# The product with v2 moved from the projections into attention, and scores kept in two PSUM banks

## The chip, the cores and the metric

The kernel runs on all 8 cores of one Trainium2 chip, each core on its own two sequences of the batch, with no exchange between cores. The metric is the device time in microseconds (us) of the slowest core. One core has five engines that run their own instruction streams in order and meet by semaphores: TensorE (PE in the rows; PEld is its weight load), VectorE (DVE), ScalarE (ACT), GpSimd (POOL), and SyncE (SP), which here only issues DMAs.

## The reference

A layer norm, then attention over blocks and a gated feed-forward on the same normalised input; both are added to the input.

```python
xn = layernorm(x)                        # x: 16 x 2048 x 1024, two sequences a core
Q, K, V = xn @ Wq.T + bq, xn @ Wk.T + bk, xn @ Wv.T + bv       # 16 heads of 64
low  = mean32(Q) @ mean32(K).T * SCALE   # 32-row blocks, 64 x 64 a head pair unit
keep = the 1024 highest entries of low - row_max, the three diagonals first
# kept blocks: exact scores and exp against the row's own maximum over kept blocks
# other blocks: exp(low) * 32 times the block mean of V
attn = (hi_out * hi_corr + low_out * low_corr) / (hi_norm * hi_corr + low_norm * low_corr + 1e-6)
r   = sigmoid((mu_r * xn + (1 - mu_r) * prev(xn)) @ W_r)
k   = square(relu((mu_k * xn + (1 - mu_k) * prev(xn)) @ W_k))
out = x + attn + r * (k @ W_v)           # this k @ W_v is "the product with v2"
```

## The kernel before

A core holds T = 4096 tokens of C = 1024 channels. The first phase is a row of numbered groups g, each eight matmuls of 512 columns that add up in one of four PSUM banks pG0 to pG3. Groups 0 to 127 make q and k. From g = 128 (`N1A`) each round Q of 512 tokens has 32 groups: v, k2, r, v2, eight of each. ScalarE and VectorE mix the inputs of k2 and r (`prev`, `mix`, into xk and xr), square the relu of k2 into kact, and take the sigmoid of r into rt; VectorE multiplies a v2 group by rt into gt (L1110), GpSimd adds the residual (L479), and SP stores the sum to part_sc. Beside it VectorE searches the threshold of the kept blocks (`search_a`, `search_b`).

Attention has 64 quarters (m or G): for each of 8 head pairs and 2 sequences (a unit u), four quarters of 512 query tokens. A quarter is 32 slots j: 2 heads by 16 key tiles. In each slot TensorE does `scores` (512 columns, L733, into a bank of pG), in the odd slots one maxima job `phase_a` of the quarter two further on (two matmuls, L715, into one of two double banks pX0, pX1, `slot_free`), in slot 12 the transpose of the row maxima (`maxima`, L724, which also takes a pX slot), and `av` of three slots before (four matmuls of 65 columns, L745, into pG3); at the end of a head four more with la (L753). ScalarE takes the exponential of each scores bank into aT (L901), copies the finished sums (`copy_o`, L887), and the low term's exponential before slot 28 (`low_exp`, L880). VectorE reduces each maxima job (`block_max`, L1000), takes `row_max`, `copy_m` and `recip`. GpSimd makes the maxima's rounding, the bias rows of rhs from the broadcast maxima mb (L494), lt, the division, and adds the partial sum xp (L526). SP stores the maxima to m_dram and loads them back broadcast as mb (`spread_m`).

No scheduler decides anything: the order on each engine is the order of the code. The first sixteen maxima jobs run one ahead of each of the groups from `FIRST_A` = 368 on, the next sixteen alone behind the last group. VectorE's program has, for each such group g: the reduction of job g - FIRST_A - 1, then `wait_ge(s_g, g + 1)` (group g done), then the group's evacuation. At `FIRST_A` TensorE waits for the loads of q and k of the first unit and the indicator rows, which can start when xnT, whose memory they take, is no longer read.

```python
                if n >= 3:
                    e.wait_ge(s_e, n - 2)       # scores n: exponential n - 3 is done
                ...
                e.matmul(pG[n % 3][:, :], lhs[u % 2][h][:, k * 128:(k + 1) * 128],
```

## Time and profile before

| | us |
|---|---|
| runs shown | 2163.37 and 2270.29, median 2216.83 |
| the profiled execution's own time | 2162.36 |
| span of its slowest core (core 4) | 2160.5 |
| spans of the eight cores | 2149.5 to 2160.5 |

The span goes from the first to the last instruction of a core; the rows are of core 4. The granted clock of TensorE was 0.983 to 0.987 of full speed on all cores. Busy time of an engine is the time in which any of its instructions ran; matmuls overlap, so a "mean" is longer than the distance of two starts.

### The profile page before, as it was taken

The numbers are of one execution on the slowest core, as the hardware profiler recorded it, in microseconds if no ns is written. First come the engines' busy times: TensorE is split into PE (matmuls) and PEld (weight loads), VectorE is DVE, ScalarE is ACT, GpSimd is POOL, SyncE is SP. The second block draws the span as 40 slices with busy tenths as digits, with TensorE's granted clock in tenths as the row PEclk, the third lists the DMA queues.
The fourth block names the chain that finished last, engine by engine and source line by source line (L and its number), as shares of the span: only waits on it lengthen the run. The fifth ranks groups of instructions, "written<-read, shape, count | busy, mean of one in ns | idle before, by whom it ended". The sixth has DMA issues, their size and how long they took to land.

```text
span 2160.5 us, 55432 instructions; the slowest of 8 cores (2149.5 to 2160.5 us)
## 1 busy us (share of the span) xinstructions
PE 1975.7 (91%) x16558; PEld 1056.8 (49%) x16558; DVE 1643.7 (76%) x1981; ACT 1460.3 (68%) x2755; POOL 570.9 (26%) x745
## 2 busy tenths in 40 slices
PE   0788998999999978999999999999999999999997
PEld 0344544444444433555555555555555555555555
DVE  2555334676774448999999999999999999999992
ACT  1344443332333321988889899999999989899998
POOL 1000000111111112333333333333333333333323
PEclk9999999999999998999999999999999999999999
DMA  9567224322222243121221221221221221221211
GB/s 173 141 176 180 73 69 106 98 98 89 83 79 90 72 124 96 34 67 38 56 66 45 52 66 44 53 66 36 60 66 43 54 66 41 56 66 34 63 36 36
DMA packets 165002, 161.42 MB, mean 75 GB/s; under 512 B 46836, under 2 KB 143220, under 8 KB 164212
## 3 DMA queue, kind: packets, MB, share of 16 engines
q1 hardware_dynamic: 154020, 131.14, 21.6%
q0 software_dynamic: 10704, 26.74, 6.2%
q8 instruction: 153, 2.51, 0.5%
q14 instruction: 125, 1.02, 0.2%
HBM read 111.17 MB, written 59.00 MB: 79 GB/s over the span
## 4 chain that ended last, share of the span: by engine, by line
PE 64%; DVE 14%; DMA 9%; issue 8%; POOL 2%; ACT 1%; SPq 1%; DVEq 0%; POOLq 0%; ACTq 0%
PE pX L715 16%; PE pG L733 15%; DVE bm L1000 11%; PE pG L745 8%; PE pG L663 8%; PE pG L688 5%; PE pG L682 4%; PE pG L695 4%; DMA xtile<-x 2%; PE pG L675 2%; DMA q_sc<-qst 2%; DMA k_sc<-qst 2%; DMA v_sc<-vst 1%; PE pG L753 1%; POOL gt L479 1%
## 5 line engine op out<-in xcount | busy, mean ns | idle before, releaser
L1000 DVE TENSOR_REDUCE bm<-pX 128x2 f32<-128x1024 f32 x1024 | 1201.3, 1218 | 104.3 <-PE pX L715 65.5
L901 ACT ACTIVATE aT<-pG 128x512 bf16<-128x512 f32 x2048 | 1119.5, 600 | 120.7 <-PE pG L745 84.6
L733 PE MATMUL pG<-rhs,lhs 128*128 128x512 bf16 x2048 | 747.9, 380 | 8.1 <-ACT aT L901 5.1
L745 PEld LDWEIGHTS pG<-vt,aT 128*128 128x128 bf16 x8192 | 480.0, 98 | 389.8 <-issue 72.3
L715 PE MATMUL pX<-lhs,rhs 128*128 128x512 bf16 x2048 | 615.1, 382 | 43.8 <-DVE mrow L1018 27.3
L745 PE MATMUL pG<-vt,aT 128*128 128x65 bf16 x8192 | 584.6, 194 | 13.1 <-ACT osum L887 4.4
L715 PEld LDWEIGHTS pX<-lhs,rhs 128*128 128x128 bf16 x2048 | 191.2, 97 | 164.3 <-issue 77.7
L494 POOL TENSOR_TENSOR rhs<-mb,bneg 64x512 bf16<-64x512 bf16 x128 | 132.7, 1037 | 459.8 <-DMA mb<-m_dram 401.5
L733 PEld LDWEIGHTS pG<-rhs,lhs 128*128 128x128 bf16 x2048 | 199.3, 97 | 26.0 <-issue 8.8
L827 ACT ACTIVATE tmp<-xnT,mu1m_mur 128x512 f32<-128x512 bf16 (+1 forms) x64 | 45.8, 718 | 215.7 <-DVE xr L961 205.9
L479 POOL TENSOR_TENSOR gt<-gt,xres 128x1024 f32<-128x1024 f32 x32 | 75.8, 2375 | 412.1 <-DVE gt L1110 391.2
L663 PE MATMUL pG<-xnT,Wq 128*128 128x512 bf16 x512 | 119.7, 391 | 39.9 <-DVE xnT L939 34.4
L663 PE MATMUL pG<-xnT,Wk 128*128 128x512 bf16 x512 | 118.6, 389 | 5.2 <-ACT qst L850 5.2
L682 PE MATMUL pG<-xk,Wk 128*128 128x512 bf16 x512 | 114.6, 383 | 5.1 <-DVE vst L1096 5.1
L688 PE MATMUL pG<-Wr,xr 128*128 128x512 bf16 x512 | 115.1, 382 | 0.0
L695 PE MATMUL pG<-Wv,kact 128*128 128x512 bf16 x512 | 114.0, 379 | 0.0
L675 PE MATMUL pG<-Wv,xnT 128*128 128x512 bf16 x512 | 113.1, 379 | 0.0
L850 ACT ACTIVATE qst<-pG,bcol_k 128x512 bf16<-128x512 f32 x64 | 43.4, 687 | 87.8 <-PE pG L663 51.6
L663 PEld LDWEIGHTS pG<-xnT,Wq 128*128 128x128 bf16 x512 | 50.2, 100 | 99.3 <-issue 46.4
L850 ACT ACTIVATE qst<-pG,bcol_q 128x512 bf16<-128x512 f32 x64 | 43.6, 686 | 74.5 <-PE pG L663 62.3
L1096 DVE TENSOR_TENSOR vst<-pG,bvb 128x512 bf16<-128x512 f32 x64 | 43.9, 689 | 60.9 <-PE pG L675 31.4
L552 POOL TENSOR_SCALAR m<-mq 128x8 bf16<-128x8 f32 x64 | 14.8, 231 | 278.2 <-DVE mq L1010 250.6
(91 smaller groups left out, 1493.8 us busy)
## 6 DMA issues: line engine op xcount, KB each, us to landing
xres<-x SPq DMA_DIRECT2D x32, 512.0 KB, 5.8
part_sc<-gt SPq DMA_DIRECT2D x32, 512.0 KB, 3.7
xp<-part_sc SPq DMA_DIRECT2D x64, 256.0 KB, 3.0
out<-stage SPq DMA_DIRECT2D x64, 256.0 KB, 2.2
xtile<-x POOLq DMA_DIRECT2D x27, 512.0 KB, 4.9
v_sc<-vst SPq DMA_DIRECT2D x32, 260.0 KB, 2.2
vt<-v_sc SPq DMA_DIRECT2D x16, 520.0 KB, 4.8
q_sc<-qst SPq DMA_DIRECT2D x64, 128.0 KB, 2.4
```

The lines of the kernel that those rows point to most:

```text
L479: e.tensor_tensor(gt[n % 2][:, :], gt[n % 2][:, :], xres[n % 2][:, :], ALU.add).then_inc(s_pa, 1)
L494: e.tensor_tensor(rhs[u % 2][h][o:o + 64, qq * 512:(qq + 1) * 512].rearrange("k (q r) -> k q r", r=32), mb[G % 2][o:o + 64, :].rearrange(" ...
L663: m = e.matmul(bank, W[tag][:, cc * C + d * 128:cc * C + (d + 1) * 128], xnT[:, cc * T + Q * QT:cc * T + (Q + 1) * QT], start=(cc == 0), s ...
L675: m = e.matmul(bank, xnT[:, cc * T + t0:cc * T + t0 + 128], W["v"][:, cc * C + half * 512:cc * C + (half + 1) * 512], start=(cc == 0), sto ...
L682: m = e.matmul(bank, W["k2"][:, cc * C + d * 128:cc * C + (d + 1) * 128], xk[:, cc * QT:(cc + 1) * QT], start=(cc == 0), stop=(cc == 7))
L688: m = e.matmul(bank, xr[:, cc * QT + tt * 128:cc * QT + (tt + 1) * 128], W["r"][:, cc * C + half * 512:cc * C + (half + 1) * 512], start=( ...
L695: m = e.matmul(bank, kact[:, cc * QT + tt * 128:cc * QT + (tt + 1) * 128], W["v2"][:, cc * C + half * 512:cc * C + (half + 1) * 512], star ...
L715: m = e.matmul(pX[sl][:, h * 512:(h + 1) * 512], rhs[u % 2][h][:, t * 128:(t + 1) * 128], lhs[u % 2][h][:, k4 * 512:(k4 + 1) * 512], start ...
L733: e.matmul(pG[n % 3][:, :], lhs[u % 2][h][:, k * 128:(k + 1) * 128], rhs[u % 2][h][:, qq * 512:(qq + 1) * 512], start=True, stop=True).the ...
L745: m = e.matmul(pO[:, t * 128:t * 128 + 65], aT[n % NAT][:, t * 128:(t + 1) * 128], vt[u % 2][:, k * 130 + h * 65:k * 130 + h * 65 + 65], s ...
L901: e.activation(aT[n % NAT][:, :], pG[n % 3][:, :], AF.Exp, scale=0.125).then_inc(s_e, 1)
L1000: e.tensor_reduce(bm[G % 2].rearrange("p (h x) -> p h x", h=2)[:, :, x:x + 1], pX[n % 2].rearrange("p (h k) -> p h k", h=2), axis=AX.X, op ...
```

## The change

The v2 groups leave the first phase, which now has 320 groups: v of round 0, then rounds of v (of the next round), k2, r. kact and rt go to DRAM (ka_sc, r_sc; 1 MB each a round), with rt ordered by head pair. Each quarter of attention loads the whole kact of its 512 tokens (kac, 128x4096 bf16, 1 MB) and its pair's 128 channels of rt (rtq, 128 KB), a quarter ahead. TensorE does the product of the quarter's tokens with the pair's 128 channels of v2 as 32 matmuls of 128 columns into bank pG2 (`product_v2`), three in each even slot from 2 to 20 and two in slot 22. VectorE multiplies by rtq in slot 26 (`gate`), and GpSimd adds that to xp, which is now loaded from x itself, ahead of the last addition. Scores alternate between pG0 and pG1. xk and xr have two buffers, the mixes are spread over other groups. `FIRST_A` is 304, with two prologue jobs ahead of each of the last sixteen groups, the transpose of quarter 0 among them, and one job left behind them.

```diff
-N1 = 384
+N1 = 320
 HAT_Q, HAT_K, HAT_V, LOW, LOWT = 86, 88, 92, 96, 98
 SEARCH0, SEARCH_STEP, N_SEARCH = 104, 6, 31
 SEL = SEARCH0 + SEARCH_STEP * N_SEARCH
-FIRST_A = 368
+XNT_FREE = 296
+FIRST_A = 304
...
+def group_at(g):
+    if g < N1A + 8:
+        return "v", 0, g - N1A
+    Q, r = divmod(g - N1A - 8, 24)
+    if Q == 7:
+        return ("k2", "r")[r // 8], 7, r % 8
+    return ("v", "k2", "r")[r // 8], Q + (r < 8), r % 8
...
+def v2_at(j):
+    if j % 2 == 1 or not 2 <= j <= 22:
+        return range(0)
+    first = 3 * (j // 2 - 1)
+    return range(first, min(first + 3, 32))
...
+            def load_v2(m):
+                (p, sq), Q, i = kq(m // 4), chunk_of(m), m % 2
+                if m >= 2:
+                    e.wait_ge(s_V, m - 1)
+                for half in range(2):
+                    e.wait_ge(s_kao[half], 16 * (Q + 1))
+                e.dma_start(kac[i][:, :], ka_sc[Q]).then_inc(s_ka2[i], 16)
+                if m >= 2:
+                    e.wait_ge(s_gv, m - 1)
+                e.wait_ge(s_ro, 16 * (Q + 1))
+                e.dma_start(rtq[i][:, :], r_sc[Q][:, p * 512:(p + 1) * 512]).then_inc(s_rt[i], 16)
...
+                if kind == "k2" and i % 4 == 3:
+                    half = i // 4
+                    e.wait_ge(s_ka, 8 * Q + i + 1)
+                    e.dma_start(ka_sc[Q][:, half * 2048:(half + 1) * 2048],
+                                kact[:, half * 2048:(half + 1) * 2048]).then_inc(s_kao[half], 16)
+                if kind == "r" and i == 7 and Q < 7:
+                    e.wait_ge(s_r, 8 * Q + 8)
+                    e.dma_start(r_sc[Q], rt[:, :]).then_inc(s_ro, 16)
...
                 load_xp(m)
                 if qq == 0 and u + 1 < 16:
                     load_qk(u + 1)
+                if m + 1 < NG:
+                    load_v2(m + 1)
...
                 e.wait_ge(s_sc, 2 * m + 2)
-                e.wait_ge(s_xp[i], 16 * (m // 2 + 1))
+                e.tensor_tensor(xp[i][:, :], xp[i][:, :], gv[i][:, :], ALU.add).then_inc(s_gx, 1)
...
-                if n >= 3:
-                    e.wait_ge(s_e, n - 2)
+                if n >= 2:
+                    e.wait_ge(s_e, n - 1)
                 if n % 16 == 0:
                     e.wait_ge(s_bias, 2 * m_ + h + 1)
-                e.matmul(pG[n % 3][:, :], lhs[u % 2][h][:, k * 128:(k + 1) * 128],
+                e.matmul(pG[n % 2][:, :], lhs[u % 2][h][:, k * 128:(k + 1) * 128],
...
+            def product_v2(m_, i):
+                t, cc, p = i // 8, i % 8, kq(m_ // 4)[0]
+                if i == 0:
+                    e.wait_ge(s_ka2[m_ % 2], 16 * (m_ // 2 + 1))
+                    if m_ >= 1:
+                        e.wait_ge(s_gv, m_)
+                m = e.matmul(pV[:, t * 128:(t + 1) * 128],
+                             kac[m_ % 2][:, cc * QT + t * 128:cc * QT + (t + 1) * 128],
+                             W["v2"][:, cc * C + p * 128:cc * C + (p + 1) * 128],
+                             start=(i == 0), stop=(i == 31))
+                if i == 31:
+                    m.then_inc(s_V, 1)
...
-                    phase_a(0, g - FIRST_A)
+                    prologue(2 * (g - FIRST_A))
+                    prologue(2 * (g - FIRST_A) + 1)
                 group(g)
-            for i in range(16):
-                if i == 8:
-                    maxima(0)
-                phase_a(1, i)
+            prologue(32)
...
+                    for i in v2_at(j):
+                        product_v2(m_, i)
...
+            def gate(m_):
+                i = m_ % 2
+                e.wait_ge(s_V, m_ + 1)
+                e.wait_ge(s_rt[i], 16 * (m_ // 2 + 1))
+                if m_ >= 2:
+                    e.wait_ge(s_gx, m_ - 1)
+                e.tensor_tensor(gv[i][:, :], pV[:, :], rtq[i][:, :], ALU.mult).then_inc(s_gv, 1)
...
+                if g > FIRST_A:
+                    prologue(2 * (g - FIRST_A - 1))
+                    prologue(2 * (g - FIRST_A - 1) + 1)
                 e.wait_ge(s_g, g + 1)
...
+                    if j == AT_GATE:
+                        gate(m_)
```

TensorE in an even and an odd slot of quarter 0 (slots 2 and 3). L733 or L763 are scores, L715 or L745 the maxima job, L745 or L775 the products with v, L794 the product with v2. Before:

```order
L733 MATMUL pG0<-rhs00,lhs00 128x512 [waits s_e]
L745 MATMUL pG3<-vt0,aT3 128x65 [waits s_e]
L745 MATMUL pG3<-vt0,aT3 128x65 x3
L753 MATMUL pG3<-vhp,la1 128x65 [waits s_la]
L753 MATMUL pG3<-vhp,la1 128x65 x3
L733 MATMUL pG1<-rhs00,lhs00 128x512 [waits s_e]
L715 MATMUL pX0<-lhs10,rhs10 128x512 [waits s_Jc]
L715 MATMUL pX0<-lhs11,rhs11 128x512
L745 MATMUL pG3<-vt0,aT4 128x65 [waits s_e,s_OE]
L745 MATMUL pG3<-vt0,aT4 128x65 x3
L733 MATMUL pG2<-rhs00,lhs00 128x512 [waits s_e]
```

After:

```order
L763 MATMUL pG0<-rhs00,lhs00 128x512 [waits s_e]
L775 MATMUL pG3<-vt0,aT3 128x65 [waits s_e]
L775 MATMUL pG3<-vt0,aT3 128x65 x3
L783 MATMUL pG3<-vhp,la1 128x65 [waits s_la]
L783 MATMUL pG3<-vhp,la1 128x65 x3
L794 MATMUL pG2<-Wv2,kac0 128x128 [waits s_ka20,s_gv]
L794 MATMUL pG2<-Wv2,kac0 128x128 x2
L763 MATMUL pG1<-rhs00,lhs00 128x512 [waits s_e]
L745 MATMUL pX0<-lhs10,rhs10 128x512 [waits s_Jc]
L745 MATMUL pX0<-lhs11,rhs11 128x512
L775 MATMUL pG3<-vt0,aT4 128x65 [waits s_e,s_OE]
L775 MATMUL pG3<-vt0,aT4 128x65 x3
```

The product stands between the even and the odd slot's scores, and pG2 is its own.

VectorE in the last groups of the first phase, where bm is the result of a maxima job's reduction, s_J says that its matmuls are done and s_g that a group is. Before (v2 groups):

```order
L1000 TENSOR_REDUCE bm0<-pX1 128x2 [waits s_g,s_J]
L1110 TENSOR_TENSOR gt0<-pG0,rt 128x512 [waits s_g,s_r,s_part0]
L1000 TENSOR_REDUCE bm0<-pX0 128x2 [waits s_J]
L1110 TENSOR_TENSOR gt0<-pG1,rt 128x512 [waits s_g,s_r]
L1000 TENSOR_REDUCE bm0<-pX1 128x2 [waits s_J]
```

After (k2 groups):

```order
L1180 TENSOR_TENSOR kact<-rl0 128x512 [waits s_g,s_rl,s_kao1]
L1056 TENSOR_REDUCE bm0<-pX0 128x2 [waits s_J]
L1056 TENSOR_REDUCE bm0<-pX1 128x2 [waits s_J]
L1180 TENSOR_TENSOR kact<-rl1 128x512 [waits s_g,s_rl]
L1056 TENSOR_REDUCE bm0<-pX0 128x2 [waits s_J]
```

Two reductions, one for each pX slot, now stand between the evacuations, each behind the wait for a group.

SP at the first quarter of a unit, where all the loads meet. Before:

```order
L339 DMA xp0<-part_sc 128x4x128 [waits s_add]
L314 DMA rhs00<-q_sc 64x2048 [waits s_S]
L314 DMA lhs00<-k_sc 64x2048
L314 DMA rhs01<-q_sc 64x2048
L314 DMA lhs01<-k_sc 64x2048
L327 DMA m_dram<-mrow1 8x128 [waits s_Jc]
L332 DMA mb1<-m_dram 64x512 [waits s_lt,s_mw]
```

After:

```order
L371 DMA xp0<-x 128x4x128 [waits s_add]
L346 DMA rhs00<-q_sc 64x2048 [waits s_S]
L346 DMA lhs00<-k_sc 64x2048
L346 DMA rhs01<-q_sc 64x2048
L346 DMA lhs01<-k_sc 64x2048
L380 DMA kac1<-ka_sc 128x4096 [waits s_V,s_kao0,s_kao1]
L384 DMA rtq1<-r_sc 128x512 [waits s_gv,s_ro]
L359 DMA m_dram<-mrow1 8x128 [waits s_Jc]
L364 DMA mb1<-m_dram 64x512 [waits s_lt,s_mw]
```

The two loads for the product go ahead of the maxima's store.

## Rows read from the trace of the kernel before

**Rows 1.** The page, busy us (share of the span) and instructions of each engine.

```profile
PE 1975.7 (91%) x16558; PEld 1056.8 (49%) x16558; DVE 1643.7 (76%) x1981; ACT 1460.3 (68%) x2755; POOL 570.9 (26%) x745
```

**Rows 2.** Stretches: us, busy time and count by engine, granted clock, DMA share, GB/s.

```profile
661.00:787.00 126.00, 121.78 (x556) 54.34 (x554) 57.88 (x94) 45.17 (x74) 22.63 (x10) 0.99 0.28 91
787.00:798.00 11.00, 0.09 (x2) 0.12 (x2) 0.59 (x2) 0.60 (x1) 0.00 (x0) 0.69 0.84 153
798.00:835.00 37.00, 36.77 (x161) 15.68 (x161) 22.58 (x22) 4.78 (x8) 7.04 (x3) 0.96 0.19 65
835.00:856.40 21.40, 14.99 (x34) 2.61 (x35) 19.45 (x19) 2.21 (x3) 6.28 (x8) 0.59 0.51 118
856.40:2115.00 1258.60, 1203.37 (x12436) 690.90 (x12434) 1176.43 (x1177) 1135.75 (x2228) 452.41 (x646) 1.00 0.21 52
```

**Rows 3.** Timeline of TensorE, slots 4 to 6: start us, duration us, instruction.

```profile
1207.37 0.38 PE L733 MATMUL pG<-rhs,lhs 128*128 128x512 bf16 x1
...
1207.70 0.38 PE L733 MATMUL pG<-rhs,lhs 128*128 128x512 bf16 x1
...
1208.47 0.38 PE L733 MATMUL pG<-rhs,lhs 128*128 128x512 bf16 x1
```

**Rows 4.** The same, slot 2 and the wait in slot 3.

```profile
1205.56 0.38 PE L733 MATMUL pG<-rhs,lhs 128*128 128x512 bf16 x1
...
1207.24 0.28 PE L745 MATMUL pG<-vt,aT 128*128 128x65 bf16 x4 [0.20 <-ACT osum L887]
```

**Rows 5.** The maxima of slots 11 and 13 on TensorE, and VectorE beside them.

```profile
1211.23 0.59 PE L715 MATMUL pX<-lhs,rhs 128*128 128x512 bf16 x2
...
1213.45 0.59 PE L715 MATMUL pX<-lhs,rhs 128*128 128x512 bf16 x2 [0.43 <-DVE mrow L1018]
...
1212.13 1.17 DVE L1000 TENSOR_REDUCE bm<-pX 128x2 f32<-128x1024 f32 x1
...
1214.15 3.49 DVE L1000 TENSOR_REDUCE bm<-pX 128x2 f32<-128x1024 f32 x3 [0.73 <-PE pX L715]
```

**Rows 6.** Exponentials on ScalarE; last row: scores that waited for one, without maxima.

```profile
1207.90 3.29 ACT L901 ACTIVATE aT<-pG 128x512 bf16<-128x512 f32 x6 [0.31 <-PE pG L745]
...
2119.39 3.04 ACT L901 ACTIVATE aT<-pG 128x512 bf16<-128x512 f32 x6 [0.33 <-PE pG L745]
...
2120.14 0.38 PE L733 MATMUL pG<-rhs,lhs 128*128 128x512 bf16 x1
```

**Rows 7.** Groups of instructions: count, busy us, mean ns, idle before (page; 1010 to 2140).

```profile
L1096 DVE TENSOR_TENSOR vst<-pG,bvb 128x512 bf16<-128x512 f32 x64 | 43.9, 689 | 60.9 <-PE pG L675 31.4
...
L526 POOL TENSOR_TENSOR stage<-stage,xp 128x512 f32<-128x512 f32 x57 | 72.2, 1267 | 11.9 <-POOL stage L519 11.9
```

**Rows 8.** The last mix (chain of waits), and the first maxima job (timeline).

```profile
782.00 0.76 DVE xr L961
...
797.92 1.01 PE L715 MATMUL pX<-lhs,rhs 128*128 128x512 bf16 x2 [10.91 <-DMA lhs<-k_sc]
```

**Rows 9.** Timeline: the end of a k2 group and its square; a group of r and a reduction.

```profile
786.63 0.38 PE L682 MATMUL pG<-xk,Wk 128*128 128x512 bf16 x1
...
787.86 0.42 DVE L1103 TENSOR_TENSOR kact<-rl 128x512 bf16<-128x512 bf16 x1 [0.70 <-ACT rl L861]
...
802.17 1.89 PE L688 MATMUL pG<-Wr,xr 128*128 128x512 bf16 x8
...
804.24 1.23 DVE L1000 TENSOR_REDUCE bm<-pX 128x2 f32<-128x1024 f32 x1 [0.93 <-PE pG L688]
```

**Rows 10.** 64 matmuls of 128 columns (timeline); weight loads of attention (page).

```profile
251.75 3.74 PE L612 MATMUL pX<-bneg,Wq 128*128 128x128 bf16 x64
...
L745 PEld LDWEIGHTS pG<-vt,aT 128*128 128x128 bf16 x8192 | 480.0, 98 | 389.8 <-issue 72.3
```

**Rows 11.** Start of a unit, 1265 to 1283: GB/s in 40 slices; GpSimd's bias.

```profile
GB/s 0 0 0 251 318 92 246 92 258 351 140 213 215 209 264 228 228 182 100 109 18 18 5 0 36 11 84 50 0 43 118 118 161 213 272 261 125 29 8 0
...
1279.86 2.15 POOL L494 TENSOR_TENSOR rhs<-mb,bneg 64x512 bf16<-64x512 bf16 x2 [4.71 <-DVE bm L1000]
```

More of the change, by code:

```diff
@@ L42 @@
 NAT = 6
-AT_M, AT_OUT = 12, 10
+AT_M, AT_OUT, AT_GATE = 12, 10, 26
 def tile_at(g):
@@ L164, in build_program @@
         hx.close()
-        xres = [sb(f"xres{i}", [128, C], F32, h1) for i in range(2)]
+        xk1 = sb("xk1", [128, 8 * QT], BF, h1)
         tmp = [sb(f"tmp{i}", [128, QT], F32, h1) for i in range(2)]
@@ L254, in build_program @@
         s_r = sem("s_r")
-        s_gt = sem("s_gt")
-        s_xr = [sem(f"s_xr{i}") for i in range(2)]
-        s_pa = sem("s_pa")
-        s_part = [sem(f"s_part{i}") for i in range(2)]
+        s_kao = [sem(f"s_kao{i}") for i in range(2)]
+        s_ro = sem("s_ro")
+        s_ka2 = [sem(f"s_ka2{i}") for i in range(2)]
+        s_rt = [sem(f"s_rt{i}") for i in range(2)]
+        s_V = sem("s_V")
+        s_gv = sem("s_gv")
+        s_gx = sem("s_gx")
         s_E = sem("s_E")
@@ L396, in sync_prog @@
                     load_qk(0)
+                    for h in range(2):
+                        e.dma_start(lhs[1][h][64 - 64 * h:128 - 64 * h, :], c_eall).then_inc(s_E, 16)
+                    e.wait_ge(s_hc, 6)
                     e.wait_ge(s_lay, 4 * 16)
@@ L474, in prefill @@
                 e.wait_ge(s_pre, 2 * u + 2)
-            for n in range(32):
-                e.wait_ge(s_gt, 2 * n + 2)
-                e.wait_ge(s_xr[n % 2], 16 * (n // 2 + 1))
-                e.tensor_tensor(gt[n % 2][:, :], gt[n % 2][:, :], xres[n % 2][:, :], ALU.add).then_inc(s_pa, 1)
-                if n == 27:
-                    prefill(0)
+            prefill(0)
             def bias(G):
```

233 lines of the change are left out of this document (113 added, 120 removed).

## The prediction

> **What bounds the kernel now.** I read the page's busy table first: TensorE shows 91% [rows 1], the most of any engine, but that is an average over stages. So next the table of busy time by stretch [rows 2]. It gives two stages: projections up to 798 us, a short mixed stretch to 856 us in which the first maxima of attention start, and then attention, 64 quarters of 32 slots. From 856.4 to 2115 us 62 quarters pass, so one takes 1258.6 / 62 = 20.3 us.
>
> Inside a quarter the timeline of TensorE [rows 3] shows what a pair of slots costs: scores at 1207.37, next scores at 1207.70, and scores of the next pair of slots at 1208.47: 1.10 us, with one maxima job and two products of the weights in it. The reader should see that the starts follow without a gap; a scores matmul "lasts" 0.38 us but the next starts 0.22 us later. Sixteen pairs are 17.6 us. The other 2.7 us are stops. In slots 2 and 3 the four small matmuls with la and a wait for ScalarE's copy of the sums make the pair 1207.37 - 1205.56 = 1.8 us here and 1.68 as a rule (the same in slots 18 and 19) [rows 4]. In slots 12 and 13 the transpose of the maxima takes one of the two pX slots, so that the next maxima wait for a whole VectorE reduction: from 1211.23 to 1213.45, 2.2 us instead of 1.1 [rows 5]. VectorE's reductions follow each other by (3.49 - 1.23) / 2 = 1.13 us [rows 5], hardly slower than TensorE's 1.10. TensorE and VectorE bound attention together; ScalarE is behind them, its exponentials can follow by (3.04 - 0.60) / 5 = 0.49 us [rows 6], under 16 us for 32.
>
> **Removed: 64 product groups from the projections.** One group is eight matmuls of 512 columns at 0.216 us, 1.73 us, and these stretches are TensorE's (121.8 busy of 126 us [rows 2]). 64 x 1.73 = 110.5 us go. Their gate on VectorE (0.69 us [rows 7]), the residual on GpSimd and the partial sums' stores lay beside TensorE and give nothing. VectorE's remaining work is squeezed into 24 groups instead of 32 per round, which may cost TensorE some evacuation waits, while v's stores no longer queue behind the partial sums' stores: I take 0, from -10 to +15.
>
> **The wait ahead of the first maxima** is 11 us now [rows 2]: the loads begin when xnT is free. After the change eight groups (13.8 us) instead of four cover them, but half a megabyte of kact goes ahead on the same queue, and VectorE comes later to the last mix. From the last mix (ended at 782.76) to the first maxima at 797.92 it is 15 us at present [rows 8]; with 2 us for kact's store and 2 us of lateness it is 19, less 13.8: 5 us. Gain 6.
>
> **The mixed stretch changes its shape, and this is the first loss.** Now one maxima job goes ahead of each of 16 groups, and sixteen more follow alone: 798 to 856.4, 58.4 us. Afterwards two go ahead of each group, which fills both pX slots. VectorE's order (second piece of the order) is decisive: it takes the two reductions of a group only behind its wait for the group before. The row at 804.24 shows that wait: the reduction begins 0.1 us after the group that began at 802.17 and took 1.89 ended [rows 9]. Then TensorE cannot put out the next pair of jobs while its group is being waited for: group, reductions and jobs go one after the other. From the end of a group of r: reduction at +0.13, second at +1.26, its end at +2.48, second job at +2.63 (reduction's end to matmul 0.15 [rows 5]), group at +3.06, its end at +4.95. In a group of k2 the square comes between, done 1.27 us after the group (787.01 to 788.28 [rows 9]), so the period is 6.0 us. 8 x 6.0 + 7 x 4.95 + 4.7 at the ends = 87.5 us at full clock. TensorE works under half of that. Between 835 and 856 us, where it also worked in short bursts, the granted clock was 0.59 [rows 2], that is mostly the lower of its two levels; with all matmuls at that level the periods are 8.15 and 7.1 us and the sum 122.5. I take the middle, 105: 105 - 58.4 = +46.5 (bounds +29 and +64).
>
> The Trainium skill bears on this ("TensorE: Matmul & The Clock Gate", "Why this matters for your kernels"): idle gaps between bursts bring the clock back to half. By it alone the stretch is nearer to 122 than to 87.5 us, 17 us more in the sum than I take.
>
> **Added: 32 matmuls of 128 columns a quarter.** No row of the present attention shows them; the nearest are the 64 of 128x128 by 128 columns in the projections, 3.74 us for 64, 0.056 us each [rows 10]. The upper bound is that each also pays its weight load in full, 98 ns [rows 10]; against it, the four 65-column products that begin at 1207.24 leave room for the next scores at 1207.37, 0.03 us each with a weight load each [rows 3, 4]. I take 0.056: three per even slot, so a pair with them is 1.10 + 0.17 = 1.27 us.
>
> **Scores in two banks: the second loss.** Scores n now wait for exponential n-2 instead of n-3. The loop can be read off: scores 1207.37 to 1207.75, exponential starts 1207.90 (0.15 later), takes 0.60, and where scores really wait for an exponential they start 0.14 us behind its end (2119.39 + 0.60 to 2120.14) [rows 3, 6]. 0.38 + 0.15 + 0.60 + 0.14 = 1.27 us for two slots. So every pair costs 1.27, with product or without, where a pair now needs 1.10 to 1.13: even with the product placed elsewhere, its time would be lost.
>
> The quarter: 13 ordinary pairs x 1.27 = 16.5. The pairs (2,3) and (18,19) stay at 1.67, since the product runs inside the wait for the copy: 3.3. The pair (12,13) stays near 2.15: there too the product is hidden. ScalarE's low exponential at slot 28 (0.5 us) now has no spare bank behind it: +0.2. Sum 22.2, with 0.1 of scatter 22.3 us, +2.0 on 62 quarters = +124. The last two have no maxima and now run at ScalarE's 0.49 a slot, some 17.6 us; the loop makes them 20.9: +6.6.
>
> The gate on VectorE reads 512 columns of PSUM like the vst row, 0.69 us [rows 7]. It is hidden, since reductions at 1.13 under a pair of 1.27 leave 2 us a quarter; without that cover it would cost 64 x 0.65 = 42 us. GpSimd's further addition, about 1.3 us as its present one [rows 7], falls into its idle time: it waits 4.7 us for the bias even in a prefill quarter [rows 11]; only the last one shows, +2.
>
> **The loads.** Each quarter reads 1 MB of kact more, 64 MB in all, issued at the quarter's start ahead of the maxima's store and broadcast on SP (third piece of the order). In three of four quarters they are through before the maxima are. In the fourth they meet the 1 MB of q and k. There the present loads run at some 220 GB/s [rows 11], so 2.4 MB need 11 to 13 us from about 1 us on, and the maxima's store, due at 10 us, comes some 3 us late; the bias has about as much in hand. I take +5 us in all, bounds 0 and 64.
>
> **Sum**, against the profiled execution's own 2162.4 us (span 2160.5 and 1.9 around it): 2162.4 - 110.5 - 6 + 46.5 + 124 + 6.6 + 2 + 5 = 2230 us, 3.1% more. The median shown, 2216.8, is the middle of 2163.4 and 2270.3; my number is for executions like the lower one, and the comparison is with 2163.
>
> **Rivals.** (a) The bank loop does not bind, and only the product's columns count. Then 8 pairs cost 1.27, 5 cost 1.13, three keep 5.5: 21.4 us a quarter, +65 instead of +124, last two unchanged; with the mixed stretch at full clock 2162 - 116.5 + 29 + 68 + 7 = 2150 us, not slower. It decides if a pair without product stays under about 1.15. The rows of the loop speak against it. Faster by 2% needs a quarter under 20.8 besides; I see no row for it. (b) The loads delay the maxima's broadcast: the bias, then the low term's exponential, come about 4 us late in every fourth quarter, 16 x 4 = 64 instead of 5: 2289 us. For it: the queue is first in, first out; against it: 4.7 us of GpSimd's wait. (c) The product's weights are not hidden: 0.098 instead of 0.056 us, 64 x 24 unhidden x 0.042 = 65 us: 2295.
>
> The Trainium skill ("TensorE: Matmul & The Clock Gate", "Back-to-back issue gap") gives 81 ns as the sustained spacing of 128-column matmuls with a weight load each, an estimate of +38 us, 2268; the trace's 0.056 us in such a stream disagrees, and I follow the trace. The page "Perfetto Trace Analysis" ("Matmuls") wants independent groups rotated through different banks; by that rule the third bank is worth something, as the loop says.
>
> **Chances.** Forecast (2182 to 2288, from full clock and 21.8 us a quarter to half clock and 22.7): 0.65; (a) 0.15; (b) 0.12; (c) 0.08. A measurement here tells 2% from no change: the border is at 2206 above and 2119 below. Of the forecast 0.12 lie below the border, of (a) 0.04 below 2119. So slower 0.73, same 0.23, faster 0.04. The range 2172 to 2290 leaves out most of (a) and the upper parts of (b) and (c).
>
> **What would show it.** A quarter of 22.2 to 22.4 us; in plain slots scores starting 0.14 us behind the exponential two before; a pair without product (slots 24 to 27) as long as one with it; the product's matmuls 0.056 us apart; VectorE idle ahead of reductions and the gate free; periods of 5 to 8 us between 304 and 319 and a clock below 1 there; attention starting at about 787 us. A quarter under 21.5 would refute the loop, one over 23 would point to (b) or (c), and a mixed stretch under 80 us would refute my reading of VectorE's order.

## The result, and the profile after

The changed kernel takes 2243.7 us in the median against 2215.0 us for the kernel before, measured beside it; the ratio is 1.036, with a 95% interval of 1.034 to 1.039. It is slower. Executions of a kernel come in two groups some per cent apart, in the upper of which the cores of one die run longer at a lower clock, and 2215.0 lies between the two groups, so the ratios here, which compare lower group with lower group, are not quotients of the medians, and the rows of e_early, whose profiled execution is of the upper group, are from a core of its other die.

The forecast of 2230 started from an execution of 2162.4 us. The profiled execution of the changed kernel took 2253.3 us, 90.9 more than that one; it is 9.6 us longer than the median, and 1.036 stands for some 79 us (an estimate: 0.0364 x 2162.4). Its slowest core is core 3 with 2251.5; the others lie between 2204.6 and 2249.5, a spread of 2% where it was 0.5%. The busy table of the page, which answers to [rows 1]:

```profile
PE 2045.9 (91%) x18094; PEld 1205.0 (54%) x18094; DVE 1670.2 (74%) x1981; ACT 1505.4 (67%) x2755; POOL 576.1 (26%) x777
```

TensorE's share is 91% as before, so this table does not tell what happened. The table by stretch does. First six rounds of the kernel before (core 4), then seven rounds and the mixed stretch of the kernel after (core 3); columns as in [rows 2]:

```profile
404.30:759.20 354.90, 339.73 (x1613) 154.92 (x1612) 220.75 (x369) 117.92 (x192) 58.80 (x25) 1.00 0.28 91
```

```profile
362.20:657.30 295.10, 294.79 (x1427) 136.83 (x1426) 210.98 (x373) 139.99 (x222) 3.82 (x2) 1.00 0.21 78
663.60:762.70 99.10, 60.87 (x193) 19.42 (x194) 39.26 (x41) 11.13 (x19) 3.94 (x7) 0.83 0.14 42
```

A round went from 59.15 to 42.2 us. That is 17.0 us less, of which eight groups of 1.73 are only 13.8: TensorE was idle for 15.2 us in six rounds before and is for 0.3 us in seven now. What it waited for stands in the groups of instructions of the same six rounds, kernel before (last columns: idle time before them and what ended it):

```profile
L682 PE MATMUL pG<-xk,Wk 128*128 128x512 bf16 x384 | 86.3, 384 | 5.1 <-DVE vst L1096 5.1
...
L650 PE MATMUL pX<-cnt,rmb_all 128*128 128x16 f32 x44 | 7.2, 238 | 10.1 <-DVE cnt L985 10.1
```

All of it ended with VectorE: its counts of the threshold search (10.1 us), and its work ahead of the k2 groups (5.1 us).

The whole difference by stretches, core 4 before and core 3 after:

| stretch | before, us | after, us | difference |
|---|---|---|---|
| start to the first maxima job | 797.9 | 663.6 | -134.3 |
| first maxima job to the first scores | 58.4 | 99.1 | +40.7 |
| quarters 0 to 61 | 1260.0 | 1435.5 | +175.5 |
| last two quarters and the end | 44.3 | 53.3 | +9.0 |

**A plain quarter.** The timeline of TensorE in plain slots (core 3), which answers to [rows 3]; L763 is scores, L794 the product:

```profile
1301.82 0.38 PE L763 MATMUL pG<-rhs,lhs 128*128 128x512 bf16 x1
...
1302.16 0.33 PE L794 MATMUL pG<-Wv,kac 128*128 128x128 bf16 x3
...
1302.33 0.38 PE L763 MATMUL pG<-rhs,lhs 128*128 128x512 bf16 x1
...
1303.09 0.38 PE L763 MATMUL pG<-rhs,lhs 128*128 128x512 bf16 x1
...
1303.60 0.38 PE L763 MATMUL pG<-rhs,lhs 128*128 128x512 bf16 x1
```

A pair takes 1303.60 - 1302.33 = 1.27 us, 1.10 in [rows 3]. The exponential that the last of these scores waits for, from ScalarE's timeline:

```profile
1302.35 1.10 ACT L957 ACTIVATE aT<-pG 128x512 bf16<-128x512 f32 x2 [0.17 <-PE pG L775]
```

It ends at 1303.45, and the scores start 0.15 us behind. Over the whole of attention the lower half of these distances lies at 0.143 to 0.145 us, and the median quarter (here and below the sum of the medians of its 32 distances between scores) is 22.39 us instead of 20.17. VectorE has time left now; its timeline around the gate (L1086):

```profile
1312.11 5.13 DVE L1056 TENSOR_REDUCE bm<-pX 128x2 f32<-128x1024 f32 x4 [0.38 <-PE pX L745]
...
1317.15 0.68 DVE L1086 TENSOR_TENSOR gv<-pG,rtq 128x512 f32<-128x512 f32 x1
```

A reduction of four jobs is 5.13 us, 1.28 each: it follows TensorE's jobs, ends with one and waits 0.38 for the next, where three followed each other by 1.13 in [rows 5]. The gate fits between.

**The mean quarter is longer than the median one**: 23.15 us on core 3, and the excess stands at the start of a unit, in the one quarter of four that also loads q and k. There the mean is 24.57, in the next quarter 22.91, in the other two 22.53. The timeline at the start of unit 1 shows the sequence (SP's queue, GpSimd, ScalarE and TensorE in order of time, other rows left out):

```profile
867.81 0.29 SPq L359 DMA_DIRECT2D m_dram<-mrow  x1
...
873.63 1.08 SPq L364 DMA_DIRECT2D mb<-m_dram  x2
...
877.53 2.15 POOL L529 TENSOR_TENSOR rhs<-mb,bneg 64x512 bf16<-64x512 bf16 x2 [9.03 <-DMA mb<-m_dram]
...
881.01 0.63 ACT L936 ACTIVATE la<-lt 128x512 bf16<-128x512 f32 x1 [2.93 <-POOL lt L538]
...
882.27 0.59 PE L763 MATMUL pG<-rhs,lhs 128*128 128x512 bf16 x1 [3.12 <-ACT aT L957]
...
894.34 0.29 SPq L359 DMA_DIRECT2D m_dram<-mrow  x1
...
895.75 1.08 SPq L364 DMA_DIRECT2D mb<-m_dram  x2
```

The maxima's store, 2 KB, is issued at 867.81, and SP can issue the load behind it only when it has landed: 5.8 us later. A quarter later it is 1.4 us (894.34 to 895.75). In the trace the two loads for the product, issued at 861.85 and 862.41, landed at 872.87 and 873.40, and SP went on at 873.63: the store was through when they were. The bias comes late, then the low exponential; ScalarE waits for it for 2.93 us with the ordinary exponentials behind it, and TensorE's scores for 3.12 us. Behind that stop the scores "last" 0.59 instead of 0.38 us; the next two stretches show why:

```profile
879.00:882.20 3.20, 0.16 (x5) 0.03 (x1) 1.69 (x2) 1.19 (x3) 2.71 (x4) 0.98 0.20 42
882.20:885.90 3.70, 3.62 (x21) 1.84 (x22) 1.23 (x1) 2.33 (x5) 2.77 (x3) 0.56 0.00 0
```

For 3.7 us the granted clock is 0.56, near the lower of its levels. So a late broadcast costs a stop, and can cost a piece of attention at half the clock behind it. The clock did not fall each time: of the 15 unit starts at which q and k are loaded, 6 have such a fall in their first two quarters on core 3, and these 6 hold 28 of the 38 us that the loads cost there. Core 3 is the worst one: on the six cores whose scores are all in the trace the 62 quarters take 1408.8 to 1435.5 us, which is 12 to 39 us over 62 x 22.53, 25 on average.

**The mixed stretch**, timeline of TensorE and VectorE (core 3; L719 is a k2 group, L725 an r group, L745 maxima jobs, L1180 the square):

```profile
670.67 2.14 PE L745 MATMUL pX<-lhs,rhs 128*128 128x512 bf16 x4 [2.63 <-DVE bm L1056]
672.60 2.51 PE L719 MATMUL pG<-xk,Wk 128*128 128x512 bf16 x8
675.96 0.43 DVE L1180 TENSOR_TENSOR kact<-rl 128x512 bf16<-128x512 bf16 x1 [4.31 <-ACT rl L914]
677.67 2.15 PE L745 MATMUL pX<-lhs,rhs 128*128 128x512 bf16 x4 [2.56 <-DVE bm L1056]
...
746.95 0.59 PE L745 MATMUL pX<-lhs,rhs 128*128 128x512 bf16 x2 [0.54 <-DVE mrow L1074]
748.08 0.59 PE L745 MATMUL pX<-lhs,rhs 128*128 128x512 bf16 x2 [0.54 <-DVE bm L1056]
748.51 1.89 PE L725 MATMUL pG<-Wr,xr 128*128 128x512 bf16 x8
751.95 0.59 PE L745 MATMUL pX<-lhs,rhs 128*128 128x512 bf16 x2 [1.55 <-DVE bm L1056]
```

Group, square, reductions, jobs stand one after the other. A period is 7.0 us with a k2 group here (677.67 - 670.67), 7.3 on average; with an r group it is 5.0 us (751.95 - 746.95), all instructions at full speed. The granted clock fell to its lower level nine times between 660 and 725 us, where the k2 groups are, and not in the rest of the stretch.

### The profile page after: what moved, and what is told of

Same layout as the page of the kernel before. It is cut to its first block, busy times and chain, and to the rows that moved or that the text cites. A ratio compares the mean times of both kernels' runs of the same rounds, so it can differ in the third digit from the quotient of the medians.

```text
span 2251.5 us, 59016 instructions; the slowest of 8 cores (2204.6 to 2251.5 us)
## 1 busy us (share of the span) xinstructions
PE 2045.9 (91%) x18094; PEld 1205.0 (54%) x18094; DVE 1670.2 (74%) x1981; ACT 1505.4 (67%) x2755; POOL 576.1 (26%) x777
## 3 DMA queue, kind: packets, MB, share of 16 engines
q14 instruction: 129, 1.06, 0.2%
## 4 chain that ended last, share of the span: by engine, by line
PE 65%; DVE 11%; issue 11%; DMA 9%; ACT 2%; POOL 1%; SPq 0%; DVEq 0%; POOLq 0%; ACTq 0%
PE pG L763 16%; PE pX L745 14%; DVE bm L1056 9%; PE pG L700 8%; PE pG L775 7%; PE pG L719 5%; PE pG L712 5%; PE pG L725 4%; PE pG L794 3%; DMA m_dram<-mrow 2%; DMA xtile<-x 2%; DMA k_sc<-qst 2%; DMA q_sc<-qst 1%; DMA mb<-m_dram 1%; ACT aT L957 1%
## 5 line engine op out<-in xcount | busy, mean ns | idle before, releaser
L1056 DVE TENSOR_REDUCE bm<-pX 128x2 f32<-128x1024 f32 x1024 | 1244.4, 1225 | 200.4 <-PE pX L745 147.4
L957 ACT ACTIVATE aT<-pG 128x512 bf16<-128x512 f32 x2048 | 1143.9, 597 | 237.8 <-PE pG L775 192.8
L763 PE MATMUL pG<-rhs,lhs 128*128 128x512 bf16 x2048 | 779.3, 381 | 44.9 <-ACT aT L957 39.4
L775 PEld LDWEIGHTS pG<-vt,aT 128*128 128x128 bf16 x8192 | 504.0, 98 | 331.2 <-issue 60.2
L745 PE MATMUL pX<-lhs,rhs 128*128 128x512 bf16 x2048 | 618.4, 384 | 63.2 <-DVE bm L1056 35.1
L775 PE MATMUL pG<-vt,aT 128*128 128x65 bf16 x8192 | 586.5, 194 | 2.2 <-ACT osum L943 1.5
L745 PEld LDWEIGHTS pX<-lhs,rhs 128*128 128x128 bf16 x2048 | 189.7, 97 | 181.2 <-issue 109.5
L763 PEld LDWEIGHTS pG<-rhs,lhs 128*128 128x128 bf16 x2048 | 198.2, 97 | 87.8 <-issue 56.5
L794 PE MATMUL pG<-Wv,kac 128*128 128x128 bf16 x2048 | 230.9, 220 | 0.0
L511 POOL COPY rhs<-bneg 64x2048 bf16<-64x2048 bf16 x32 | 60.4, 1888 | 322.6 <-DVE xr L1017 318.8
L794 PEld LDWEIGHTS pG<-Wv,kac 128*128 128x128 bf16 x2048 | 124.2, 97 | 6.9
L719 PE MATMUL pG<-xk,Wk 128*128 128x512 bf16 x512 | 121.6, 396 | 0.0
L725 PE MATMUL pG<-Wr,xr 128*128 128x512 bf16 x512 | 114.4, 380 | 0.0
L920 ACT ACTIVATE rt<-pG 128x512 bf16<-128x512 f32 x64 | 38.1, 597 | 98.0 <-PE pG L725 97.9
L880 ACT ACTIVATE tmp<-xnT,mu1m_muk 128x512 f32<-128x512 bf16 (+1 forms) x64 | 45.3, 718 | 73.9 <-DVE xk L1017 73.9
```

The lines of the kernel that those rows point to most:

```text
L511: e.tensor_copy(rhs[u % 2][h][o:o + 64, :].rearrange("k (q r) -> k q r", r=32), bneg[o:o + 64, u * 64:(u + 1) * 64] .rearrange("k (q r) -> ...
L719: m = e.matmul(bank, W["k2"][:, cc * C + i * 128:cc * C + (i + 1) * 128], xk[Q % 2][:, cc * QT:(cc + 1) * QT], start=(cc == 0), stop=(cc = ...
L725: m = e.matmul(bank, xr[Q % 2][:, cc * QT + tt * 128:cc * QT + (tt + 1) * 128], W["r"][:, cc * C + half * 512:cc * C + (half + 1) * 512], ...
L745: m = e.matmul(pX[sl][:, h * 512:(h + 1) * 512], rhs[u % 2][h][:, t * 128:(t + 1) * 128], lhs[u % 2][h][:, k4 * 512:(k4 + 1) * 512], start ...
L763: e.matmul(pG[n % 2][:, :], lhs[u % 2][h][:, k * 128:(k + 1) * 128], rhs[u % 2][h][:, qq * 512:(qq + 1) * 512], start=True, stop=True).the ...
L775: m = e.matmul(pO[:, t * 128:t * 128 + 65], aT[n % NAT][:, t * 128:(t + 1) * 128], vt[u % 2][:, k * 130 + h * 65:k * 130 + h * 65 + 65], s ...
```

## The experiments

Ratios are to the kernel before, measured on the same chip. Quarters are the distances of scores' starts, on one core of the profiled execution.

| kernel | ratio (95%) | median quarter | mean quarter | first maxima to scores |
|---|---|---|---|---|
| before | 1 | 20.17 | 20.32 | 58.4 |
| after | 1.036 (1.034 to 1.039) | 22.39 | 23.15 | 99.1 |
| a_two_banks | 1.065 (1.052 to 1.077) | 22.35 | 22.45 | |
| b_no_product | 1.037 (1.029 to 1.046) | 22.35 | 22.7 | |
| c_three_banks | 1.001 (0.999 to 1.004) | 20.17 | 21.71 | |
| h_gaps | 1.019 (1.017 to 1.021) | 21.6 | 22.2 | |
| d_loads_behind | 1.027 (1.019 to 1.036) | 22.39 | 22.53 | 105 |
| e_early | 1.016 (1.009 to 1.024) | | 22.72 | 46.6 |
| f_both | 1.003 (1.001 to 1.004) | | 22.58 | 48.2 |
| g_before_early | 1.005 (1.003 to 1.006) | | | 67.4 |
| i_spread_early | 1.001 (0.999 to 1.003) | | | 52.7 |
| j_vt_early | 0.999 (0.998 to 1.001) | | | 53.4 |

### a_two_banks: the kernel before with two banks, nothing else

```diff
-                if n >= 3:
-                    e.wait_ge(s_e, n - 2)
+                if n >= 2:
+                    e.wait_ge(s_e, n - 1)
...
-                e.matmul(pG[n % 3][:, :], lhs[u % 2][h][:, k * 128:(k + 1) * 128],
+                e.matmul(pG[n % 2][:, :], lhs[u % 2][h][:, k * 128:(k + 1) * 128],
```

> The kernel before with one edit: scores alternate between two PSUM banks instead of three; everything else, the product with v2 in the projections too, stays. Theory (the loop of two banks: scores, exponential, scores cost 1.27 us for two slots): the plain pairs go from 1.10 to 1.27 us, the pair of slots 12 and 13 stays near 2.2, pairs 2/3 and 18/19 near 1.67, so a quarter takes about 22.2 us instead of 20.3 and the time is 2160 + 62 x 1.9 + 6 = 2285 us, a ratio of 1.05 to 1.06. Rival (the bank loop does not bind, only the product's columns count): quarters stay near 20.3 us and the ratio is under 1.01.

Measured: ratio 1.065, lowest execution 2300.7 us, median quarter 22.35 us. Scores two slots apart, with no product between, timeline of TensorE (core 6):

```profile
1321.42 0.38 PE L733 MATMUL pG<-rhs,lhs 128*128 128x512 bf16 x1
...
1322.69 0.38 PE L733 MATMUL pG<-rhs,lhs 128*128 128x512 bf16 x1
```

They start 1.27 us apart. 62 x 2.18 and 7.6 at the end are 143 us: going from three banks to two makes 2.18 of the 2.22 us that a plain quarter lost. Quarter and ratio came out a little above the 22.2 us and 1.05 to 1.06 expected.

### b_no_product: the kernel after without 30 of 32 product matmuls

```diff
             def product_v2(m_, i):
+                if i not in (0, 31):
+                    return
```

> The changed kernel with 30 of the 32 matmuls of the product with v2 left out in each quarter (the output's feed-forward part is then wrong); banks, gate, loads and order stay. Theory (the product runs in time that the two banks cost anyway): the median quarter stays within 0.1 us of 22.4 and the time within 0.7% of the changed kernel's, ratio to before 1.03 to 1.04. Rival (the product's 1.8 us a quarter are the loss): quarters fall to 20.6 to 21.2 us and the ratio to about 1.00.

Measured: ratio 1.037, the same as with the product, median quarter 22.35 us. Timeline of TensorE (core 4):

```profile
1302.32 0.38 PE L763 MATMUL pG<-rhs,lhs 128*128 128x512 bf16 x1
...
1303.59 0.38 PE L763 MATMUL pG<-rhs,lhs 128*128 128x512 bf16 x1
```

Taking 30 of the 32 matmuls away gives 0.04 us a quarter. With two banks the product's time is free on TensorE.

### c_three_banks and h_gaps: the third bank back, without and with the product's time

c_three_banks is the kernel after with the scores' wait and banks of before; product and gate are left out, so that pG2 is free, and the loads stay (they wait for their own landing two quarters before, and GpSimd's further addition takes another tile, since nothing of the product is there).

```diff
-                if n >= 2:
-                    e.wait_ge(s_e, n - 1)
+                if n >= 3:
+                    e.wait_ge(s_e, n - 2)
...
-                e.matmul(pG[n % 2][:, :], lhs[u % 2][h][:, k * 128:(k + 1) * 128],
+                e.matmul(pG[n % 3][:, :], lhs[u % 2][h][:, k * 128:(k + 1) * 128],
...
-                    for i in v2_at(j):
-                        product_v2(m_, i)
...
-                    if j == AT_GATE:
-                        gate(m_)
```

> The changed kernel with scores back in three PSUM banks, and without the product with v2 and its gate (the feed-forward part of the output is then wrong); the loads of kact and r and the extra addition on GpSimd stay. Theory (two banks cost the quarter its 2 us): the median quarter falls from 22.35, that of the kernel with two banks and 2 of 32 product matmuls, to 20.2 us; the loads still lengthen every fourth quarter, mean about 20.6; ratio to before about 0.97 to 0.98. Rival (the new loads, the gate or GpSimd's addition lengthen the quarter): the median stays above 21 us.

h_gaps adds to it, in eleven even slots, six matmuls of 63 columns into columns of the products' bank that nothing else uses. They stand in for the three of 128 columns: together 0.34 us against 0.33, in partly other slots.

```diff
+                    if j in (4, 6, 8, 10, 12, 14, 20, 22, 24, 26, 28):
+                        product_in_gaps(m_, j)
```

> The same three banks without gate, but in 11 even slots (4 to 14 and 20 to 28) six matmuls of 63 columns into the unused columns of the bank of the products with v, which take the time of three of 128 columns (the output is wrong). It measures what the product alone would cost if it needed no bank. Theory: TensorE's plain pairs with it go from 1.10 to 1.27 to 1.29 us, one of eleven falls into the wait of slot 13, and the median quarter is 21.6 to 21.9 us, 1.4 to 1.7 more than with three banks and no product. Rival (TensorE has room for it): 20.2 to 20.6 us.

Measured for c: the median quarter is 20.17 us, exactly that of before. But the mean is 21.71 where 20.6 was expected, and the ratio 1.001 where 0.97 to 0.98 was: for the median the theory held, for the time it missed. The loss stands at the units' starts: first quarter 24.64, second 21.44, the rest 20.3. SP's queue (core 5), store and load of the maxima in the first quarter and in the second:

```profile
866.84 0.29 SPq L359 DMA_DIRECT2D m_dram<-mrow  x1
872.06 1.07 SPq L364 DMA_DIRECT2D mb<-m_dram  x2
...
891.37 0.29 SPq L359 DMA_DIRECT2D m_dram<-mrow  x1
892.73 1.07 SPq L364 DMA_DIRECT2D mb<-m_dram  x2
```

The store takes 5.2 us again, and 6.3 in the median of the units. The same loads cost 62 x (21.71 - 20.32) = 86 us here and 38 in the kernel after. Two things differ: the store is later, and TensorE's granted clock fell behind 14 of the 15 starts with q and k, not 6. That a shorter quarter leaves the late bias less time to spare would explain both, but no run tests it: c_three_banks with the loads behind the broadcast was not run. Measured for h: the median quarter is 21.6 us, the ratio 1.019. Timeline of TensorE (core 6), L807 the added matmuls:

```profile
1314.42 0.38 PE L762 MATMUL pG<-rhs,lhs 128*128 128x512 bf16 x1
...
1314.75 0.34 PE L807 MATMUL pG<-Wv,kac 128*128 128x63 bf16 x6
1314.93 0.38 PE L762 MATMUL pG<-rhs,lhs 128*128 128x512 bf16 x1
...
1315.70 0.38 PE L762 MATMUL pG<-rhs,lhs 128*128 128x512 bf16 x1
```

A pair with them is 1.28 us although three banks are there. So the product's time alone costs 1.4 us a quarter (by the stand-in), two banks alone 2.2, and both together 2.2: they are two ways of filling the same pair, and the longer one counts.

### d_loads_behind: the kernel after, the loads issued behind the maxima's broadcast

```diff
-                if m + 1 < NG:
-                    load_v2(m + 1)
                 if m + 1 < NG:
                     spread_m(m + 1)
+                if m + 1 < NG:
+                    load_v2(m + 1)
```

> The changed kernel with the two loads for the product issued behind the store and broadcast of the row maxima instead of ahead of them, output unchanged. Theory (in every fourth quarter the 1 MB of kact on the queue delays the maxima and with them slot 30 of that quarter): the mean quarter falls from 23.0 to about 22.4 to 22.5 us, the same as its median, and 30 to 40 us go, ratio to before 1.015 to 1.022. Rival (the long quarters come from the memory traffic itself, or from the loads of q and k): under 10 us go.

Measured: ratio 1.027, mean quarter 22.53 us, in the first quarter of a unit 22.53 too. SP's queue at a unit's start, and GpSimd's bias behind it (core 3):

```profile
796.11 0.29 SPq L359 DMA_DIRECT2D m_dram<-mrow  x1
797.47 1.07 SPq L364 DMA_DIRECT2D mb<-m_dram  x2
798.69 0.46 SPq L380 DMA_DIRECT2D kac<-ka_sc  x1
...
800.76 2.15 POOL L529 TENSOR_TENSOR rhs<-mb,bneg 64x512 bf16<-64x512 bf16 x2 [4.99 <-DVE bm L1056]
```

Store to load is 1.36 us, and the bias no longer ends its wait on the broadcast: its 4.99 us of idle time end with VectorE, as the 4.71 of [rows 11]. The same bytes are loaded, so it is not their amount but what is under way ahead of the store. 62 x (23.15 - 22.53) = 38 us are the loads' cost on core 3 of the kernel after; on core 1, with a mean quarter of 22.72, it was 12. The mean quarter came out as expected, the ratio above the 1.015 to 1.022 expected: from 1.036 it fell by 0.9%, some 20 us, and the two intervals just overlap. Core 3 of this run reached its first maxima job 18 us later than in the kernel after (681.6 against 663.6 us), with a granted clock of 0.83 between 60 and 270 us where it had been 0.94. The second comparison is cleaner: from e_early to f_both the same move took the ratio from 1.016 to 1.003.

### e_early: the kernel after, VectorE's reductions ahead of its wait for the group

```diff
-                if g > FIRST_A:
-                    prologue(2 * (g - FIRST_A - 1))
-                    prologue(2 * (g - FIRST_A - 1) + 1)
+                if g >= FIRST_A:
+                    prologue(2 * (g - FIRST_A))
+                    prologue(2 * (g - FIRST_A) + 1)
                 e.wait_ge(s_g, g + 1)
...
-            for k in range(30, 33):
+            for k in range(32, 33):
                 prologue(k)
```

> The changed kernel with VectorE's two reductions of a maxima pair taken ahead of its wait for the group that follows them, in the last sixteen groups of the projections, output unchanged. Theory (group, reductions and jobs go one after the other there because of VectorE's order): the stretch from the first maxima to the first scores falls from 99 to some 45 to 50 us with the clock at 1, and 50 us go, ratio to before about 1.013. Rival (the reductions' own time or the clock bounds it): it stays above 80 us and under 20 us go.

Measured: ratio 1.016. The stretch and a piece of TensorE's timeline (core 3):

```profile
648.70:695.30 46.60, 43.51 (x194) 17.54 (x194) 39.86 (x42) 9.81 (x17) 3.94 (x7) 1.00 0.26 83
```

```profile
658.27 1.89 PE L719 MATMUL pG<-xk,Wk 128*128 128x512 bf16 x8
...
661.58 1.89 PE L719 MATMUL pG<-xk,Wk 128*128 128x512 bf16 x8
...
664.28 1.89 PE L719 MATMUL pG<-xk,Wk 128*128 128x512 bf16 x8
```

Groups follow by 3.0 us instead of 7.3, and the stretch is 46.6 us at a granted clock of 1.00 where it was 99.1 at 0.83. The place of one wait in VectorE's program made 52 us of this stretch, and the clock rose with it; how much of the 52 is the clock's was not measured apart.

### f_both: d and e together

> The changed kernel with both repairs: the two loads for the product behind the maxima's broadcast on SP, and VectorE's reductions ahead of its wait in the last sixteen groups; output unchanged. Theory (the two are independent): the stretch to the first scores takes 47 us and the mean quarter 22.5 us, 2175 to 2190 us, ratio to before 1.005 to 1.015, so the two banks still cost more than the projections give back. Rival (one repair takes the other's gain): above 2200 us.

Measured: ratio 1.003 (1.001 to 1.004), a little better than the 1.005 to 1.015 expected; the stretch again (core 3), mean quarter 22.58 us:

```profile
670.20:718.40 48.20, 44.99 (x194) 18.01 (x195) 39.62 (x42) 9.84 (x17) 3.94 (x7) 0.97 0.25 79
```

Two orders of code give back 3.4 of 3.6%. What is left is the trade as such, by core 3 here against core 4 of before: first maxima job at 670.2 instead of 797.9 us, -127.7; the mixed stretch -10.2; quarters 0 to 61 in 1400.0 instead of 1260.0 us, +140.0; the end +9.0. Together that is +11 us, in an execution some 6 us above the median of f_both.

### g_before_early, i_spread_early, j_vt_early: the kernel before with the early reductions

g gives the kernel before two jobs ahead of each of the last groups, with the early reductions and GpSimd's first rounding moved to match.

```diff
                 if g >= FIRST_A:
-                    phase_a(0, g - FIRST_A)
+                    prologue(2 * (g - FIRST_A))
+                    prologue(2 * (g - FIRST_A) + 1)
                 group(g)
```

> The kernel before (product in the projections, three banks) with two maxima jobs ahead of each of the last sixteen groups and the reductions ahead of the wait, as in the repaired stretch; output unchanged. Theory: the stretch from the first maxima to the first scores falls from 58.4 to about 45 us with the clock at 1, attention stays at 20.3 us a quarter, so some 12 us go, ratio 0.993 to 0.996. Rival (the wait for the first loads or for the last maxima's broadcast grows by what the stretch loses): within 3 us of before.

Measured: ratio 1.005, where 0.993 to 0.996 was expected, and the stretch 67.4 us long instead of 58.4. Timeline of core 5, the last jobs, SP's broadcast and the first scores:

```profile
841.30 0.59 PE L713 MATMUL pX<-lhs,rhs 128*128 128x512 bf16 x2
...
848.29 0.30 SPq L327 DMA_DIRECT2D m_dram<-mrow  x1
...
851.16 1.11 SPq L332 DMA_DIRECT2D mb<-m_dram  x2
...
857.45 1.01 PE L731 MATMUL pG<-rhs,lhs 128*128 128x512 bf16 x2 [15.55 <-POOL rhs L486]
```

The jobs are done at 842, but the broadcast stands behind the last stores of the partial sums on SP, and the scores wait 15.55 us for the bias. i puts the broadcast ahead of the last two of these stores, and GpSimd's first bias ahead of its last addition; j puts the load of v there too, with its waits (the last added line stands in j alone):

```diff
+                    if n == 30:
+                        spread_m(0)
...
+                        load_vt(0)
                     e.wait_ge(s_pa, n + 1)
```

> As the kernel before with the shorter mixed stretch, and besides the first store and broadcast of the row maxima on SP, and GpSimd's first bias, moved ahead of the last two and the last of the residual's 32 steps; output unchanged. Theory (in the version without this move the first scores waited 15 us for that broadcast, which stood behind the last stores of the partial sums): the first scores come some 12 us earlier, at 45 to 50 us behind the first maxima, and about 10 us go against before, ratio 0.993 to 0.997. Rival (the broadcast is late for another reason): ratio 1.00 or more.

> As the version with the early broadcast, and also the first unit's load of v moved ahead of the last two stores of the partial sums on SP; output unchanged. Theory (the version without it had its first scores 6 us earlier but then TensorE waited 7.7 us for v, which stood behind those stores): that wait goes, some 5 to 8 us, ratio to before 0.996 to 0.998, no more than a measurement can just tell. Rival (the next wait, for the partial sums or the maxima of quarter 1, takes its place): 1.000 or more.

Measured: 1.001 and 0.999; both missed the gain that was expected (0.993 to 0.997 and 0.996 to 0.998). In i the first scores come 52.7 us behind the first maxima instead of 67.4, so the places of the broadcast and the bias had made that wait, but the loop stops again at once (timeline of TensorE, core 7; L747 are the products with v):

```profile
851.22 0.59 PE L735 MATMUL pG<-rhs,lhs 128*128 128x512 bf16 x2 [0.81 <-DVE gt L1129]
...
861.31 0.38 PE L747 MATMUL pG<-vt,aT 128*128 128x65 bf16 x4 [7.69 <-DMA vt<-v_sc]
```

The first products wait 7.69 us for v, until 861.31, and only then does the loop go on. In j the first scores of core 2 are at 854.8, against 856.2 in the kernel before. The early reductions are worth 52 us where the jobs are packed among groups that were waited for, and nothing in the kernel before: there the stretch became 5 us shorter, and the time did not change by what can be measured. Where the 5 us went was not followed up. No version here beats the kernel before by what can be measured. f_both with a third bank for scores would be the natural next one; it was not built, since pG2 is the product's and pG3 the products' with v, so that a bank would have to be freed first.

## Why the prediction was wrong, and where it held

The forecast was 2230 us, 3.1% above its own basis; measured were 2243.7 and 3.6%, inside the range and on the forecast side. That the sum came this near is in part luck: it hides errors of opposite sign. By terms, with the stretches above (core 3 of an execution of 2253.3 us, so the whole is 10 us above the median):

| term | predicted, us | measured, us |
|---|---|---|
| 64 groups, with VectorE's squeeze | -110.5 | -129.1 |
| wait ahead of the first maxima | -6 | -5.2 |
| mixed stretch | +46.5 | +40.7 |
| plain quarters, 62 | +124 | +137.6 |
| the loads | +5 | +37.9 |
| last two quarters, last addition | +8.6 | +9.0 |
| all | +67.6 | +90.9 |

**The step that failed is the loads: "I take +5 us in all, bounds 0 and 64".** Measured are 38 on core 3 and 12 to 39 on the six cores; d_loads_behind takes them away. Rival (b) was the mechanism: the store behind the loads, the broadcast late, then the low exponential. What failed inside the term is not the lateness. The store was forecast "some 3 us late", and from its issue to that of the load behind it the median at unit starts on core 3 is 4.7 us (up to 7.0) instead of 1.36: 3.3 us late. It is the slack, "the bias has about as much in hand". I took it from GpSimd's 4.7 us of idle time [rows 11], the wrong row: that wait ended with VectorE, not with the broadcast, and it shows how early GpSimd is free, not how late its result may come. The chain goes on over the low exponential on ScalarE, and 3.1 us reached TensorE at unit 1. Rival (b), at 0.12, names the right chain and is high in size (64): 16 x 2.04 = 33 in the first quarters of the units, and 16 x 0.38 = 6 in the second ones, measured from the 22.53 of the rest. I had not thought of the clock, which fell behind 6 of these starts; they hold 28 of the 38 us.

**A second step failed, in the other direction: the projections gained 18.6 us more than taken, outside my bounds of -10 to +15.** The term was "VectorE's remaining work is squeezed", taken as 0. I counted the groups' own time and looked at VectorE only for what it might cost. TensorE had waited 15.2 us in six rounds for VectorE's counts and its work ahead of the k2 groups. With eight groups' gates gone from VectorE, xk and xr doubled and the mixes spread, those waits are gone. Which of these three did it was not tried.

**The mixed stretch was read rightly.** I gave 6.0 and 4.95 us for the periods at full clock, 8.15 and 7.1 at half. Measured are 5.0 for r, from 725 us on at full clock, and 7.3 for k2, between the two. The sum by the measured periods is 8 x 7.3 + 7 x 5.0 + 5.9 at the ends = 99.3, against 105 as taken. e_early shows the cause, VectorE's order, by removing it. The Trainium skill ("TensorE: Matmul & The Clock Gate", "Why this matters for your kernels"), which led to an estimate near 122, agrees in kind: the clock did fall between bursts, to 0.83 on average; but among the r groups, where TensorE's stops were shorter (1.55 us against 2.6), it stayed at full speed, and at 99.1 us the stretch came nearer to my middle than to 122.

**The quarter: mechanism right, 0.2 us too short.** Said were 22.3 us; the median is 22.39 and the mean of undisturbed quarters 22.53. The 1.27 of a pair with product or without, the 0.14 us behind the exponential two before, 1.675 for slots 2 and 3 and 2.07 for 12 and 13 are as said. Slots 28 to 31 take 1.50 + 1.38 = 2.88 us, where I had 2 x 1.27 + 0.2 = 2.74: 0.14 more. Slots 30 and 31 had taken 1.31 us already in the kernel before, which I had counted as a plain pair. Slots 14 and 15, behind the transpose, take 1.38 us in this kernel and in a_two_banks, 0.11 more than a plain pair; slots 12 and 13 give 0.08 back. Together that is most of the 0.2 by which +2.0 a quarter became +2.22. Rival (a) is out by a_two_banks, and its counterpart holds as well: b_no_product shows the product's time as free.

**The product's matmuls.** Three of them take 0.33 us at 1302.16 above, and one by itself lasts 0.22, by its group on the page:

```profile
L794 PE MATMUL pG<-Wv,kac 128*128 128x128 bf16 x2048 | 230.9, 220 | 0.0
```

So they start (0.33 - 0.22) / 2 = 0.055 us apart; 0.056 was taken from [rows 10], and rival (c) is out. The Trainium skill ("TensorE: Matmul & The Clock Gate", "Back-to-back issue gap") has 81 ns for this spacing; this row does not agree with it either.

**The last two quarters**, the gate under VectorE's idle time and GpSimd's addition went as said. Of the other signs, attention starts at 762.7 us and not at about 787, by the projections and the mixed stretch; and the mean quarter of core 3, 23.15 us, is over the 23 that was to point to (b) or (c). Two slips of the working change nothing in the forecast: (a)'s sum has +68 where its line has +65, and in [rows 9] the reduction begins 0.18 us behind the group's end (804.24 against 804.06), not 0.1.
